# One stored copy of V in 32-key blocks, and P V in 32-row TensorE tiles of 64 moving columns

### What is the reference?

```python
WINDOW, HEADS, DIM_HEAD, DEPTH = 32, 16, 64, 6

def local_attention(q, k, v):                 # (b, h, n, d)
    nw = n // WINDOW
    bq, bk, bv = (t.reshape(b, h, nw, WINDOW, d) for t in (q, k, v))
    def look(t):                              # previous block, then own block
        p = jnp.pad(t, ((0, 0), (0, 0), (1, 0), (0, 0), (0, 0)))
        return jnp.concatenate([p[:, :, :nw], p[:, :, 1:]], axis=3)
    bk2, bv2 = look(bk), look(bv)
    sim = jnp.einsum('bhwie,bhwje->bhwij', bq, bk2) * 8.0
    sim = jnp.where(mask, -jnp.finfo(sim.dtype).max, sim)   # it < jb, it > jb + 32, jb == -1
    attn = jax.nn.softmax(sim, -1)
    return jnp.einsum('bhwij,bhwje->bhwie', attn, bv2)      # P V

def attn_layer(x, Wqkv, qs, ksc, Wo):
    q, k, v = split(x @ Wqkv)                 # 16 heads of 64
    q, k = rotary(l2norm(q) * qs), rotary_inverse_scale(l2norm(k) * ksc)
    return heads_to_columns(local_attention(q, k, v)) @ Wo

def ffn_layer(x, g, bln, W1, b1, W2, b2):
    a, gate = split((layernorm(x) * g + bln) @ W1 + b1)
    return a * gelu(gate) @ W2 + b2

for i in range(6):
    x = attn_layer(shift_tokens(x), ...) + x
    x = ffn_layer(shift_tokens(x), ...) + x
```

### What was edited?

V2 keeps each 32-key block once: even blocks on quarters 0 and 2 of the partitions, odd ones on quarters 1 and 3, in three buffers. Sixteen copies and two halo copies a stage become eight copies. P V now multiplies one 32-key block with all queries that see it, 64 moving columns at most, in tiles of 32 rows by 64 columns; a window's two halves are summed in PSUM in two phases, the second of which waits for the first (`oh_done`). The result lies in four banks, two of which (4 and 5) are also the banks of the transposes and of the output projection, so these wait for its eviction. `b_oto` becomes one instruction of 128 x 1024. Both `b_att` of a chunk need both halves of PT. For even windows the keys are read with the own block first, so that the transposed weights have even blocks on the same quarters as V2, and the mask follows. In the schedule `c_h0` goes ahead of `b_att0`, `b_pto1` ahead of `b_att1`, and `c_h2` and `b_pto3` ahead of `b_att2`.

```diff
@@ -57,9 +57,9 @@
 SCHEDULE = """b_rcq a_mx0 a_xs+1 a_vs0 a_v0 a_v1 b_rq a_my0 a_x0 a_xh+1 b_scale0 a_rot0 a_vs1 a_y0 b_lnq b_max0 a_sqy0 b_rqt
     b_sub0 b_s0 a_rot1 b_nrm0 a_sqx0 a_mx1 b_s1 a_my1 a_x1 a_y1 c_xb a_sqy1 c_wo w_h0 b_s2 b_sum0 b_sub1
     a_norm0 a_xl+1 w_h1 a_sqx1 b_exp0 c_xs c_zl a_rck c_mu w_l0 b_s3 c_var b_nrm1 c_zsq a_halo a_x2 a_lnk a_rot2
-    c_rs a_rot3 a_y2 a_rh a_sqy2 b_pt0 b_pto0 b_scale1 b_pt1 c_zh b_att0 w_l2 b_max1 a_rl b_att1 a_sp0 b_pto1 a_sqx2
-    c_h0 c_zn b_exp1 a_mx2 a_sp1 a_my2 b_oto0 c_gelu0 b_sum1 b_wo a_x3 c_wl c_gelu1 a_kn0 b_pto2 c_h1 b_pt2 c_hm0
-    a_y3 a_kn1 b_xb a_mx3 a_sqy3 a_sqx3 b_pt3 c_hm1 c_wh b_att2 c_h2 a_norm1 w_h2 a_my3 c_hm2 b_att3 b_pto3 c_down
+    c_rs a_rot3 a_y2 a_rh a_sqy2 b_pt0 b_pto0 b_scale1 b_pt1 c_zh c_h0 b_att0 w_l2 b_max1 a_rl b_pto1 a_sp0 b_att1 a_sqx2
+    c_zn b_exp1 a_mx2 a_sp1 a_my2 b_oto0 c_gelu0 b_sum1 b_wo a_x3 c_wl c_gelu1 a_kn0 b_pto2 c_h1 b_pt2 c_hm0
+    a_y3 a_kn1 b_xb a_mx3 a_sqy3 a_sqx3 b_pt3 c_hm1 c_wh c_h2 b_pto3 b_att2 a_norm1 w_h2 a_my3 c_hm2 b_att3 c_down
     c_gelu2 c_fin w_l1 b_oto1""".split()
 LAG = {"w": 0, "a": 0, "b": 1, "c": 2}
...
@@ -109,7 +109,8 @@
     kk = np.arange(KEYS)
     seen = (kk[None, :] >= a[:, None]) & (kk[None, :] <= a[:, None] + W)
     first = seen & ~((np.arange(P)[:, None] < W) & (kk[None, :] < W))
-    mask = np.where(np.stack([first, seen, np.roll(first, DH, 0)], 1), 0.0, NEG)
+    own_first = lambda x: np.roll(x, W, 1)
+    mask = np.where(np.stack([own_first(first), own_first(seen), own_first(np.roll(first, DH, 0)), seen], 1), 0.0, NEG)
 
     ind = np.zeros((P, W + 1), f32)
...
-        V2 = sb("V2", [P, 2, 4 * C, 512])
+        V2 = sb("V2", [P, 3, 2 * C, 512])
         E = sb("E", [P, C, HP, 2, KEYS])
...
@@ -294,27 +295,13 @@
             def windows(m):
 
                 e.wait_ge(s["vs_done"], m * 4 + 4)
-                if m:
-                    e.wait_ge(s["v2_halo"], m * 32)
-                if m >= 2:
-                    e.wait_ge(s["o_done"], (m - 1) * C)
+                if m >= 3:
+                    e.wait_ge(s["o_done"], (m - 2) * C + 1)
                 for r in range(2):
                     for w in range(NW):
-                        e.dma_start(V2[r * DH + W:(r + 1) * DH, m % 2, C * w:C * w + C, :],
+                        p0 = r * DH + w % 2 * W
+                        e.dma_start(V2[p0:p0 + W, m % 3, w // 2::2, :],
                                     Vs[w * W:(w + 1) * W, r, :, :]).then_inc(s["v2_in"], 16)
-                    for w in range(NW - 1):
-                        e.dma_start(V2[r * DH:r * DH + W, m % 2, C * w + C:C * w + 2 * C, :],
-                                    Vs[w * W:(w + 1) * W, r, :, :]).then_inc(s["v2_in"], 16)
-                    e.dma_start(V2[r * DH:r * DH + W, m % 2, 1, :], Vs[P - W:P, r, 0, :]).then_inc(s["v2_in"], 16)
-
-            def halo(m):
-
-                e.wait_ge(s["v2_in"], (m + 1) * 256)
-                if m:
-                    e.wait_ge(s["o_done"], (m - 1) * C + 1)
-                for r in range(2):
-                    e.dma_start(V2[r * DH:r * DH + W, 1 - m % 2, 0, :],
-                                V2[r * DH + W:(r + 1) * DH, m % 2, 4 * C - 1, :]).then_inc(s["v2_halo"], 16)
 
             def keys(m):
...
-                halo(m)
...
@@ -533,6 +519,8 @@
                             c0 = c * P + w * W
                             rows = slice(r * DH, (r + 1) * DH)
                             k = Kb[rows, h, c0 - W:c0 + W].rearrange("p (a k) -> p a k", a=2) if c0 else last_and_first(rows, h)
+                            if w % 2 == 0:
+                                k = k[:, ::-1, :]
                             ins = mm(ps[w * W:(w + 1) * W, 2 + r, h * KEYS:(h + 1) * KEYS].rearrange("p (a k) -> p a k", a=2),
                                      Qb[rows, h, c0:c0 + W], k, False, True, skip_group_check=True,
...
@@ -543,6 +531,8 @@
                 c = i // 2
                 if i % 2 == 0:
                     e.wait_ge(s["pn_done"], n * C + c + 1)
+                    if n or c:
+                        e.wait_ge(s["ots_done"], n * C + c)
                 elif i == 3:
                     e.wait_ge(s["xb_done"], n * C + 1)
                 elif n:
@@ -551,31 +541,42 @@
                     if i == 0 and h == 1:
                         e.wait_ge(s["e_done"], n * C + C)
                     if i == 1 and h == HQ - 1:
-                        e.wait_ge(s["v2_in"], n * 256 + 256)
-                    if i == 2 and h == 1:
-                        e.wait_ge(s["ots_done"], n * 4 + 2)
+                        e.wait_ge(s["v2_in"], n * 128 + 128)
                     ins = e.transpose(ps[:, (PTB, WO)[i % 2], h * P:(h + 1) * P], E[:, c, i % 2 * HQ + h, :, :], ident[:, :])
                 ins.then_inc(s["pt_done"], 1)
 
             def b_att(n, i):
 
-                c, heads = i // 2, range(i % 2 * HQ, i % 2 * HQ + HQ)
-                e.wait_ge(s["pts_done"], n * 4 + i + 1)
-                for h in heads[::2]:
-                    for w in range(NW):
-                        for r, h in ((0, h), (1, h + 1), (0, h + 1), (1, h)):
-                            rows = slice(r * DH, (r + 1) * DH)
-                            ins = mm(ps[h % 2 * DH:(h % 2 + 1) * DH, 2 + r, h // 2 * P + w * W:h // 2 * P + (w + 1) * W],
-                                     V2[rows, n % 2, C * w + c, h * DH:(h + 1) * DH], PT[rows, h, w * W:(w + 1) * W],
-                                     tile_position=(r * DH, h % 2 * DH))
-                if i % 2:
-                    ins.then_inc(s["o_done"], 1)
+                c, phase = i // 2, i % 2
+                if phase == 0:
+                    e.wait_ge(s["pts_done"], n * 4 + 2 * c + 2)
+                else:
+                    e.wait_ge(s["oh_done"], n * C + c + 1)
+                blocks = (((4 * c, 0, 2 * W), (4 * c + 2, 2 * W, 2 * W)),
+                          ((4 * c + 1, W, 2 * W), (4 * c + 3, 3 * W, W), (4 * c - 1, 0, W)))
+                for step in range(6):
+                    for r in range(2):
+                        for slot in range(2):
+                            half = (slot + phase) % 2
+                            for odd in range(2):
+                                if step >= 2 * len(blocks[slot]):
+                                    continue
+                                pair, (block, q0, width) = step % 2, blocks[slot][step // 2]
+                                if block < 0 and n % G == 0:
+                                    continue
+                                h = half * HQ + 2 * pair + odd
+                                rows = slice(r * DH + slot * W, r * DH + (slot + 1) * W)
+                                ins = mm(ps[odd * DH:(odd + 1) * DH, 2 + 2 * half + r, pair * P + q0:pair * P + q0 + width],
+                                         V2[rows, (n - (block < 0)) % 3, block % 8 // 2, h * DH:(h + 1) * DH],
+                                         PT[rows, h, q0:q0 + width], phase == 0 and step == 0, True, skip_group_check=True,
+                                         tile_position=(r * DH + slot * W, odd * DH))
+                ins.then_inc(s[("oh_done", "o_done")[phase]], 1)
 
             def out_proj(n, c):
 
                 if c == 0 and n % G == 0:
                     e.wait_ge(s["wo_in"], n // G * 16 + 16)
-                e.wait_ge(s["ots_done"], n * 4 + 2 * c + 2)
+                e.wait_ge(s["ots_done"], n * C + c + 1)
                 for h in range(HP):
                     ins = mm(ps[:, WO, 0:P], wo[:, h, :], OT[:, c, h, :], h == 0, h == HP - 1)
                 ins.then_inc(s["wo_done"], 1)
...
@@ -1079,12 +1080,11 @@
                 act(PT[:, i % 2 * HQ:i % 2 * HQ + HQ, :], ps[:, (PTB, WO)[i % 2], :]).then_inc(s["pts_done"], 1)
 
             def b_oto(n, c):
-                for i in range(2):
-                    if i == 0:
-                        e.wait_ge(s["o_done"], n * C + c + 1)
-                    if i == 0 and n:
-                        e.wait_ge(s["wo_done"], (n - 1) * C + c + 1)
-                    act(OT[:, c, 4 * i:4 * i + 4, :], ps[:, 2 + i, :]).then_inc(s["ots_done"], 1)
+                e.wait_ge(s["o_done"], n * C + c + 1)
+                if n:
+                    e.wait_ge(s["wo_done"], (n - 1) * C + c + 1)
+                act(OT[:, c, :, :].rearrange("p (r x y) t -> p x r y t", r=2, x=2),
+                    ps[:, 2:6, 0:2 * P].rearrange("p (x r) (y t) -> p x r y t", x=2, y=2)).then_inc(s["ots_done"], 1)
 
             def c_xs(j, _):
```

More of the change, by code:

```diff
@@ L189, in program @@
         hid = sb("hid", [P, 3, T])
-        mask = sb("mask", [P, 3, KEYS], BF16)
+        mask = sb("mask", [P, 4, KEYS], BF16)
         identb = sb("identb", [P, P], BF16)
@@ L204, in program @@
         V2flat = V2[:, :, :, :].rearrange("p a w n -> p (a w n)")
-        xt = V2flat[:, 3 * S:4 * S].rearrange("p (c n) -> p c n", c=NCH)
+        xt = V2flat[:, 2 * S:3 * S].rearrange("p (c n) -> p c n", c=NCH)
```

(14 more changed lines are left out.)

### What did one profiled run look like?

The page is one execution under the profiler, slowest core; times in us unless marked ns, Lnnn a source line. Parts: engine busy times, 40 slices in busy tenths (PEclk is TensorE's granted clock), DMA queues, the critical chain, the costliest instruction groups (busy, mean ns, idle before and its releaser), DMA issues. The chain is left out here.

```text
span 1731.8 us, 76377 instructions
## 1 busy us (share of the span) xinstructions
PE 1566.5 (90%) x33938; PEld 1305.6 (75%) x33938; DVE 1238.6 (72%) x1958; ACT 1151.7 (67%) x2115; POOL 977.4 (56%) x709
## 2 busy tenths in 40 slices
PE   5879999999998999999999899999999999999986
PEld 4557778777777877877777787787778778778765
DVE  7676777677677767767767776776777677677662
ACT  2246676766767767776776777776676677767754
POOL 2145566666556666646665664675566576566541
PEclk9999999999999999999999999999999999999998
DMA  4266765675665567666567656657665666665650
GB/s 131 58 171 142 166 145 135 148 189 138 150 165 136 133 162 193 140 157 154 128 143 205 152 135 148 154 129 189 160 154 134 151 154 142 152 161 125 149 138 25
DMA packets 98569, 253.00 MB, mean 146 GB/s; under 512 B 30016, under 2 KB 36288, under 8 KB 97472
## 3 DMA queue, kind: packets, MB, share of 16 engines
q1 hardware_dynamic: 98240, 248.12, 60.5%
HBM read 44.59 MB, written 2.10 MB: 27 GB/s over the span
## 5 line engine op out<-in xcount | busy, mean ns | idle before, releaser
L790 DVE SCALAR_TENSOR_TENSOR UV<-ps,veca,rope 128x512 f32<-128x512 f32 x768 | 530.7, 744 | 165.3 <-PE ps L383 163.4
L1208 POOL TENSOR_TENSOR KK<-UV 128x512 f32<-128x512 f32 x192 | 241.4, 1278 | 395.7 <-DVE UV L790 392.4
L949 ACT ACTIVATE sq<-ps 128x512 f32<-128x512 f32 (+1 forms) x400 | 228.1, 583 | 267.4 <-PE ps L383 173.9
L1208 POOL TENSOR_TENSOR Qtb<-UV 128x512 f32<-128x512 f32 x192 | 242.9, 1286 | 73.7 <-DVE UV L790 73.7
L383 PEld LDWEIGHTS ps<-PT,V 64*64 64x64 f32 x12288 | 198.3, 135 | 91.0 <-ACT PT L949 58.2
L1213 POOL TENSOR_TENSOR E<-E,mx 128x1024 f32<-128x1024 f32 x96 | 190.8, 1987 | 126.8 <-DVE mx L863 126.8
L383 PE MATMUL ps<-PT,V 64*64 64x32 f32 x12288 | 219.7, 221 | 46.2 <-ACT PT L949 39.2
L383 PE MATMUL ps<-xh,wh 128*128 128x256 f32 x768 | 244.1, 318 | 3.9 <-issue 2.2
L1222 POOL TENSOR_TENSOR E<-E,ri 128x1024 f32<-128x1024 f32 x96 | 182.7, 1903 | 87.2 <-DVE ri L869 81.6
L383 PE MATMUL ps<-xl,wh 128*128 128x256 f32 x768 | 216.9, 282 | 2.1 <-issue 1.9
L383 PE MATMUL ps<-xh,wl 128*128 128x256 f32 x768 | 216.9, 282 | 0.6 <-issue 0.6
(11 more groups left out here) (123 smaller groups left out, 3059.5 us busy)
## 6 DMA issues: line engine op xcount, KB each, us to landing
V<-Vs SPq DMA_DIRECT2D x672, 128.0 KB
KK<-KK SPq DMA_DIRECT2D x384, 128.0 KB
Qtb<-Qtb SPq DMA_DIRECT2D x384, 128.0 KB, 2.4
rope<-in_c_rope SPq DMA_DIRECT2D x48, 512.0 KB, 4.6
raw<-in_Wqkv SPq DMA_DIRECT2D x6, 1536.0 KB, 7.5
V<-Vs SPq DMA_DIRECT2D x96, 64.0 KB
V<-V SPq DMA_DIRECT2D x96, 64.0 KB, 2.0
wo<-in_Wo SPq DMA_DIRECT2D x6, 512.0 KB
```

What stands on the lines that cost most here:

```text
L790: e.scalar_tensor_tensor(UV[:, p % 2, slot, :].rearrange("p (i t) -> p i t", i=2), ps[:, half, :].rearrange("p (i t) -> p i t", i=2), veca ...
L949: return e.activation(out, in_, f, **kw)
L1208: e.tensor_tensor(dst, u, v, op).then_inc(s["rot_done"], 1)
```

### What were the times without the change?

| engine | busy us | share | instructions |
|---|---|---|---|
| TensorE matmul (PE) | 1566.5 | 90% | 33938 |
| TensorE weight load (PEld) | 1305.6 | 75% | 33938 |
| VectorE (DVE) | 1238.6 | 72% | 1958 |
| ScalarE (ACT) | 1151.7 | 67% | 2115 |
| GpSimd (POOL) | 977.4 | 56% | 709 |
| queue q1 (DMA), 248.12 MB | | 60.5% of 16 engines | 98240 packets |

### Faster or slower?

The kernel now needs 20.9% more time.

The changed kernel takes 2092.57 us, the median of four executions (2087.22 to 2103.75), against 1732.29 us for the kernel before in the same job. The ratio is 1.2089 (95% interval 1.2043 to 1.2135): 360 us more, 7.5 us for each of the 48 stages. 1890 us had been predicted. The profiled execution has a span of 2085.4 us. An execution more than 1.5% above the fastest of its kernel is left out of every median; it is one, in the last experiment.

A forecast was written before the change was run, and what follows sets the result against it. The prediction took TensorE, busy 90% of the span, to bound the kernel where the change acts. Its terms, 2.4 + 0.9 + 0.5 - 0.5 = 3.3 us a stage, added 158 us over 48 stages: 1890 us, range 1815 to 1945.

The forecast's parts named there:

- zl can't come sooner, so TensorE idles some 3.2 us a stage: First feed-forward product, now ahead of P V: zl hangs on the second score block, so TensorE idles some 3.2 us.
- P V in the new tiles runs at about 14 ns an instruction and costs what it did: P V matmuls: 320 instructions a stage instead of 256, about 14 ns each, 4.5 us against 4.6 us, so nothing.
- The P V behind the wait takes 2.1 us and the stage ends 2.4 us later: First chunk's P V, run after the feed-forward product: 2.1 us of work behind the idle time, 2.4 us later a stage.
- The wait for the eviction before the output projection: Output projection meets the 1.08 us eviction with only one short part in between: about 0.9 us more a stage.
- The second chunk's wait for PT: Second chunk: the copy of PT must follow both transposes before any P V, 0.5 us a stage.
- The credit of 0.5 us a stage for fewer V copies: Halved V copies and single eviction, on queues that don't end the stage: 0.5 us a stage gained through earlier K and Q.
- The sum, 3.3 us a stage (158 us): Whole stage: 2.4 + 0.9 + 0.5 - 0.5 = 3.3 us more, over 48 stages 158 us.

The follow-up runs named there:

- the last experiment: Kernel before, with PT's second copies made earlier, the second chunk reordered and each P V block waiting for both PT copies: 1799.42 us, ratio 1.0373.

### Why was the prediction wrong?

The main cause of the outcome is the place of the first feed-forward product ahead of P V: with that move alone, all else as in the kernel before, the kernel took 2017.35 us (one execution) against 1731.63, 286 us more where the whole change cost 360 us. Taken back out of the changed kernel alone, it gave back 156 us. It acts in two ways. TensorE waits for zl, 151.4 us in 48 waits of about 3.2 us, and the clock falls to half at each wait. With the wait filled by useless matmuls (24 instructions, 2.9 us) the changed kernel took 1977.86 us against 2092.57: at least 115 us of the loss is clock alone.

- **zl can't come sooner, so TensorE idles some 3.2 us a stage: right.** The wait measured 3.16 us in one stage and 3.3 us at most. It could be read before the change: the product started right after zl, and GpSimd had waited 1.45 us for the second chunk's maximum. An engine that waits for its input can't deliver sooner because its customer asks sooner.
- **P V in the new tiles runs at about 14 ns an instruction and costs what it did: the rate was right at full clock, the price of nothing was not borne out.** 80 instructions take 1.14 us, as 64 did before (1.14 us), and three in five of them have 64 moving columns where all had 32. The Trainium skill, "TensorE: Matmul & The Clock Gate", section "The mechanism", says that matmuls in different tiles of the array overlap; the trace agrees, since starts lie about 14 ns apart (1.14 us / 80) while one instruction of that block is shown as 218 ns long (the median). But two kernels that differ only in tiles, banks and V copies, with the single eviction that the banks bring, are 78 us apart, as told below.
- **The P V behind the wait takes 2.1 us and the stage ends 2.4 us later: this step failed.** It priced the moved work, and all that follows in the stage, at full clock. The granted clock went from 1.00 to 0.50 in the wait and stayed for about 10 us. There a P V block took 1.66 us and not 1.14, the output projection 3.38 us and not the 2.05 us it took with the wait filled. Some 500 us of the run passed at half speed, against 48 us before. The Trainium skill, "TensorE: Matmul & The Clock Gate", section "What's actually happening", states the two levels, 1.2 and 2.4 GHz, set by how busy the engine has been; the trace agrees, which shows 1.00 ahead of the wait, 0.50 in two stretches behind it and 1.00 again after.
- **The wait for the eviction before the output projection, put at 0.9 us: 0.43 us** (20.5 us in 48 waits), and 0.68 us in a stage where the clock was kept. At half clock the two matmuls just ahead of the projection take 0.80 us and not 0.50, and so hide more of the eviction.
- **The second chunk's wait for PT, put at 0.5 us: 0.64 us** (30.7 us in 48 waits), near enough.
- **The credit of 0.5 us a stage for fewer V copies: not there.** The wait of QK for Q copies fell from 19.4 to 2.9 us. But with the old copies and only the product moved it was 8.4 us, so most of that came with the slower kernel; and in the pair that differs in tiles, banks and copies alone it was 9.3 and 9.9 us. The time in which TensorE stands without a visible reason rose from 22.0 to 45.1 us, more than the credit.
- **The sum, 3.3 us a stage (158 us), was near for the waits and held nothing for the clock.** One undisturbed stage of each kernel, before, with the wait filled and with the change, from one transpose of R, which comes once a stage, to the next (start and end | length, busy us of PE, PEld, DVE, ACT, POOL, granted clock, DMA share, GB/s):

```profile
678.86:711.48 32.62, 30.75 (x704) 26.10 (x702) 24.40 (x38) 23.30 (x43) 19.22 (x14) 1.00 0.66 156
564.27:600.85 36.58, 34.03 (x793) 28.95 (x791) 24.54 (x39) 23.30 (x41) 19.17 (x14) 1.00 0.43 100
256.63:296.87 40.24, 35.15 (x768) 29.92 (x766) 24.70 (x39) 23.16 (x41) 19.18 (x14) 0.87 0.41 96
```

So waits and moved work cost 4.0 us a stage and the clock 3.7 us where it is at half for about 10 us, (1 - 0.87) x 2 x 40.24, as in 34 of the 47 such stretches of the changed kernel. Their sum, 7.6 us, is about the measured 7.5. The clock's part was not in the forecast at all; over the whole run, filling the wait gave back 2.4 us a stage (115 us / 48) net of the other waits that it ran into.

What is not the place of the product was measured from the other side. The changed kernel with the product put back took 1936.66 us, since P V then waited 1.9 us for the second copy of PT, and the clock fell behind most of these waits too, for some 290 us in all. With that copy made earlier as well (ahead of ScalarE's work on zs) it took 1873.81 us, 219 us under the changed kernel and 142 us above the kernel before. The kernel before, given only these earlier copies of PT, the second chunk's order that goes with them and the rule that P V waits for both copies, took 1799.42 us against 1735.11. So the coupling with its schedule costs 64 us, and tiles, banks and V copies together 78 us. The 286 us and the 142 us add up to more than the 360 us: the long wait for zl also covers the wait for the second copy of PT in the first chunk.

The changed kernel less the kernel before with the product moved, 2092.57 less 2017.35 or 75 us, looks like the same number and isn't the same thing, since the changed kernel has the coupling as well. There the wait for PT is 30.7 us against 2.5, that for the eviction 20.5 against 1.7, and the time without a visible reason 45.1 against 32.7.

What makes up the 78 us was not taken apart by a run. Two differences between these kernels would cover it, by an estimate: the gaps without a releaser (56.3 us against 24.6, 32 us), and the clock (0.951 against 0.978: 183 us at half speed against 79, which costs at most half of the 104 us between them, 52 us). Why the gaps come stays open. All kernels have 10 to 17 us of them within QK blocks; within P V blocks the kernels with 32-row tiles have 18 to 29 us, those with the old tiles 3 to 7 us. There no instruction waits for a semaphore, in the changed kernel the place moves on by one to three instructions from stage to stage, and the new program has 36818 TensorE matmuls where the old had 33938. That speaks for something tied to the length of the instruction stream, but no run here varied the length alone. Of the 34 falls of the clock at 1873.81 us, 13 have such a gap as TensorE's last idle time before them and 16 a wait for sq; of the 16 falls at 1799.42 us, 2 and 7. So the gaps can be behind a part of the lower clock; that they cause it isn't shown.

### What carries over to other kernels?

Before a product is moved ahead of other work on an in-order engine, look up when its last operand is ready and whether the engine that makes it was itself waiting; if both say no slack, the move turns useful work into a wait. On TensorE, price such a wait twice: its length, and the work behind it at half clock, here 3.7 us in an undisturbed stage on top of 4.0. A change that makes two stages of a pipeline meet (both halves of PT before any P V) costs its own waits even when each instruction is as fast as before, and the copy that is made earlier for it delays the others of its engine: here the wait for sq grew more than the one for PT.

### What did the runs show of the hardware?

- A wait of 3.16 us took the clock from 1.00 to 0.50 for about 10 us of work behind it, and all 48 such waits of the run were followed by a fall. Of 43 waits of about 1.9 us, 33 were, and not always at once: behind one the next 1.14 us block still ran at full speed, behind another it took 1.36 us.
- 24 matmul instructions with no purpose in 2.9 us of waiting made the kernel 115 us faster (2092.57 to 1977.86 us, mean granted clock 0.880 to 0.971).
- Eight tiles of 32 rows and 64 columns, writing to four banks, run an fp32 P V instruction of up to 64 moving columns every 14 ns at full clock (80 in 1.14 us); four tiles of 64 x 64 with 32 columns one every 18 ns (64 in 1.14 us).
